# A depthwise convolution on TensorE: contiguous runs of images with shared zero columns, three PSUM banks per convolution

### What does this kernel compute?

```python
qk = conv2d(x, w_qk, b_qk, pad=0)
q, k = jnp.split(qk, 2, axis=1)
v = conv2d(x, w_v, b_v, pad=0)
cape = conv2d(v, w_cape, b_cape, pad=2, groups=DIM)
q = im2cswin(conv2d(q, w_q5, b_q5, pad=2, groups=DIM) + cape)
k = im2cswin(conv2d(k, w_k5, b_k5, pad=2, groups=DIM) + cape)
...
return windows2img(out, H_SP, W_SP, H, W) + cape
```

### What does the change do?

The operand tiles become one run of 32 images of 32 columns with one zero column between neighbours, and one more at each end. A convolution is cut by images, not by halves: parts of 12, 10 and 10 images, that is 396, 330 and 330 columns with their zero columns, one PSUM bank each. PSUM holds two convolutions at a time, not three; the operand slots stay three, and TensorE's loop is unrolled over six. VectorE takes a result in three pieces. The load of filter rows is issued as two transfers of 64 partitions, not as one of 128. Semaphore counts follow.

```diff
+    BANKS = 2
+    PARTS = ((0, 12), (12, 22), (22, IMAGES))
...
-        xh = [sb(f"b_xh{i}", [P, IMAGES, WP + 2], F32R) for i in range(SLOTS)]
-        xl = [sb(f"b_xl{i}", [P, IMAGES, WP + 2], F32R) for i in range(SLOTS)]
+        xh = [sb(f"b_xh{i}", [P, 2 + IMAGES * (WP + 1)], F32R) for i in range(SLOTS)]
+        xl = [sb(f"b_xl{i}", [P, 2 + IMAGES * (WP + 1)], F32R) for i in range(SLOTS)]
...
-        ps = ctx.enter_context(nc.psum_tensor("b_ps", [P, SLOTS, 2, 512], F32))
+        ps = ctx.enter_context(nc.psum_tensor("b_ps", [P, BANKS, len(PARTS), 512], F32))
...
-            return t[:, :, 1:WP + 1].rearrange("p b (h w) -> p b h w", h=2)
+            return view(t[:, :], 1, [[WP + 1, IMAGES], [WH, 2], [1, WH]])
...
-                src = bass.AP(tensor=row.tensor, offset=row.offset, ap=[[1, PW], [U5, HEIGHT], [1, HEIGHT * U5]])
-                pool.dma_start(t5[r][:, :], src).then_inc(t_landed[r], 16)
+                for u in range(PW):
+                    src = bass.AP(tensor=row.tensor, offset=row.offset + u, ap=[[U5, HEIGHT], [1, HEIGHT * U5]])
+                    pool.dma_start(t5[r][u * HEIGHT:(u + 1) * HEIGHT, :], src).then_inc(t_landed[r], 16)
...
-                for h in range(2):
-                    at = lambda t: view(raw[t][:, :], (h * C8 + c) * WH, [[2 * C8 * WH, IMAGES], [1, WH]])
-                    src = ps[:, p, h, :].rearrange("p (b w) -> p b w", w=WH)
+                for n, (b0, b1) in enumerate(PARTS):
+                    at = lambda t: view(raw[t][:, :], b0 * 2 * C8 * WH + c * WH,
+                                        [[2 * C8 * WH, b1 - b0], [C8 * WH, 2], [1, WH]])
+                    src = view(ps[:, p, n, :], 0, [[WP + 1, b1 - b0], [WH, 2], [1, WH]])
...
-            with pe.Fori(0, CG * STEPS // SLOTS) as m:
-                n = m * SLOTS
-                for p in range(SLOTS):
-                    pe.wait_ge(lo, n * 2 + 2 * (p + 1))
-                    pe.wait_ge(done, n * 2 + 2 * (p + 1))
+            with pe.Fori(0, CG * STEPS // (BANKS * SLOTS)) as m:
+                n = m * (BANKS * SLOTS)
+                for j in range(BANKS * SLOTS):
+                    p, q = j % SLOTS, j % BANKS
+                    pe.wait_ge(lo, n * 2 + 2 * (j + 1))
+                    pe.wait_ge(done, n * 3 + 3 * (j + 1))
...
-                        for h in range(2):
-                            cols = slice(1 + h * WH - d, 1 + (h + 1) * WH - d)
-                            last = matmul3(pe, ps[:, p, h, :], th[p][:, wt], tl[p][:, wt],
-                                           xh[p][:, :, cols], xl[p][:, :, cols], start=d == 0, stop=d == 1)
+                        for k, (b0, b1) in enumerate(PARTS):
+                            src = slice(1 + b0 * (WP + 1) - d, 1 + b1 * (WP + 1) - d)
+                            last = matmul3(pe, ps[:, q, k, 0:(b1 - b0) * (WP + 1)], th[p][:, wt], tl[p][:, wt],
+                                           xh[p][:, src], xl[p][:, src], start=d == 0, stop=d == 1)
```

More of the change, by code:

```diff
@@ L569, in store @@
             def store(n, g, k):
-                sp.wait_ge(done, g * (2 * STEPS) + (2 * C8 * (k + 1) + 2 * SLOTS))
+                sp.wait_ge(done, g * (3 * STEPS) + (3 * C8 * (k + 1) + 3 * BANKS))
                 sp.sem_inc(passed, 1)
@@ L594, in _ @@
             load("v0", 0)
-            sp.wait_ge(t_landed[RING - 1], 16)
+            sp.wait_ge(t_landed[RING - 1], 32)
             load("q", 0)
@@ L609, in _ @@
             for t in xh + xl:
-                for w in (0, WP + 1):
-                    pool.memset(t[:, :, w:w + 1].bitcast(F32), 0.0).then_inc(cleared, 1)
+                for o, z in ((0, IMAGES + 1), (1 + IMAGES * (WP + 1), 1)):
+                    pool.memset(view(t[:, :], o, [[WP + 1, z]]).bitcast(F32), 0.0).then_inc(cleared, 1)
             def load(n, r):
                 row = a["w5"][bass.ds(n, 1), :]
-                src = bass.AP(tensor=row.tensor, offset=row.offset, ap=[[1, PW], [U5, HEIGHT], [1, HEIGHT * U5]])
-                pool.dma_start(t5[r][:, :], src).then_inc(t_landed[r], 16)
+                for u in range(PW):
+                    src = bass.AP(tensor=row.tensor, offset=row.offset + u, ap=[[U5, HEIGHT], [1, HEIGHT * U5]])
+                    pool.dma_start(t5[r][u * HEIGHT:(u + 1) * HEIGHT, :], src).then_inc(t_landed[r], 16)
             for r in range(RING):
@@ L635, in _ @@
                     act.wait_ge(prod, gg * (2 * STEPS) + (j + 1))
-                    act.wait_ge(t_landed[r], gg * (16 * 2 * STEPS // RING) + 16 * (j // RING + 1))
+                    act.wait_ge(t_landed[r], gg * (32 * 2 * STEPS // RING) + 32 * (j // RING + 1))
                     act.activation(matrices(th[p][:, :]), toeplitz_rows(t5[r]), ACT.Copy).then_inc(hi, 1)
@@ L641, in _ @@
         def _(dve):
-            dve.sem_inc(done, 2 * SLOTS)
+            dve.sem_inc(done, 3 * BANKS)
             dve.wait_ge(b_landed, 16)
@@ L656, in take @@
             def take(gg, j):
-                (tile, c), p = place(j), j % SLOTS
+                (tile, c), p = place(j), j % BANKS
                 dve.wait_ge(prod, gg * (2 * STEPS) + (j + SLOTS + 1))
@@ L661, in take @@
                 if tile[0] != "v":
-                    dve.wait_ge(done, gg * (4 * STEPS) + (2 * (j // STEPS * STEPS + c + 1) + 2 * SLOTS))
-                for h in range(2):
-                    at = lambda t: view(raw[t][:, :], (h * C8 + c) * WH, [[2 * C8 * WH, IMAGES], [1, WH]])
-                    src = ps[:, p, h, :].rearrange("p (b w) -> p b w", w=WH)
+                    dve.wait_ge(done, gg * (6 * STEPS) + (3 * (j // STEPS * STEPS + c + 1) + 3 * BANKS))
+                for n, (b0, b1) in enumerate(PARTS):
+                    at = lambda t: view(raw[t][:, :], b0 * 2 * C8 * WH + c * WH,
+                                        [[2 * C8 * WH, b1 - b0], [C8 * WH, 2], [1, WH]])
+                    src = view(ps[:, p, n, :], 0, [[WP + 1, b1 - b0], [WH, 2], [1, WH]])
                     if tile[0] == "v":
```

### What does the profiler show before the change?

The page is one execution under the profiler, slowest core; times in us unless marked ns, Lnnn a source line. Parts: engine busy times, 40 slices in busy tenths (PEclk is TensorE's granted clock), DMA queues, the critical chain, the costliest instruction groups (busy, mean ns, idle before and its releaser), DMA issues. The chain is left out here.

```text
span 14057.3 us, 230568 instructions
## 1 busy us (share of the span) xinstructions
PE 13382.5 (95%) x75776; PEld 11097.1 (79%) x75776; DVE 10912.7 (78%) x14129; ACT 8450.3 (60%) x11182; POOL 4846.6 (34%) x3804
## 2 busy tenths in 40 slices
PE   6988889999999899999999999969999999999999
PEld 5888866666666677777777777759999999999999
DVE  4444456666666588888888888879999999999999
ACT  5887843333333377777777777745555555555555
POOL 1111111111111166666666666633333333333332
PEclk9999999999999999999999999989999999999999
DMA  6999986776677655555555555534444444444443
GB/s 157 240 230 237 238 250 238 252 253 241 232 241 241 215 136 136 137 141 143 142 143 137 136 136 139 144 107 129 121 120 126 128 126 128 114 128 126 127 127 89
DMA packets 2103363, 2329.41 MB, mean 166 GB/s; under 512 B 212738, under 2 KB 1991746, under 8 KB 2044226
## 3 DMA queue, kind: packets, MB, share of 16 engines
q1 hardware_dynamic: 1860354, 1839.83, 44.8%
q0 software_dynamic: 242688, 486.86, 16.2%
HBM read 1507.09 MB, written 817.40 MB: 165 GB/s over the span
## 5 line engine op out<-in xcount | busy, mean ns | idle before, releaser
L77 PE MATMUL e_ps<-e_xh,e_th 128*128 128x480 f32 (+7 forms) x8640 | 2947.0, 341 | 68.6 <-DVE e_xl L1417 68.6
L79 PE MATMUL e_ps<-e_xh,e_tl 128*128 128x480 f32 (+7 forms) x8640 | 2955.5, 342 | 0.0
L78 PE MATMUL e_ps<-e_xl,e_th 128*128 128x480 f32 (+7 forms) x8640 | 2948.4, 341 | 0.0
L1064 DVE TENSOR_REDUCE c_nmax<-c_ps_s 128x2 f32<-128x512 f32 x2048 | 1407.7, 687 | 762.8 <-PE c_ps_s L919 710.0
L1024 ACT ACTIVATE c_prob<-c_ps_s,c_nmax 128x256 f32<-128x256 f32 x4096 | 1718.1, 472 | 407.1 <-DVE c_nmax L1064 379.7
L77 PEld LDWEIGHTS e_ps<-e_xh,e_th 128*128 128x128 f32 x8640 | 1621.8, 188 | 154.3 <-DVE e_xl L1417 70.1
L1355 POOL TENSOR_TENSOR e_g<-e_t 128x3777 f32<-128x3777 f32 x192 | 1245.3, 6486 | 1432.2 <-DVE e_xl L1417 1403.2
L78 PEld LDWEIGHTS e_ps<-e_xl,e_th 128*128 128x128 f32 x8640 | 1624.1, 188 | 86.9
L79 PEld LDWEIGHTS e_ps<-e_xh,e_tl 128*128 128x128 f32 x8640 | 1622.4, 188 | 80.6
L77 PE MATMUL b_ps<-b_xh,b_th 128*128 128x512 f32 x3456 | 1510.8, 437 | 177.1 <-DVE b_xl L652 177.1
L637 ACT ACTIVATE b_th<-b_t 128x384 fp32r<-128x384 f32 x576 | 519.8, 903 | 1908.2 <-PE b_ps L79 1478.4
(11 more groups left out here) (150 smaller groups left out, 27560.9 us busy)
## 6 DMA issues: line engine op xcount, KB each, us to landing
e_t<-kpad POOLq DMA_DIRECT2D x384, 944.8 KB, 10.5
b_t<-in_w POOLq DMA_DIRECT2D x576, 192.0 KB, 12.0
q<-a_tok SPq DMA_DIRECT2D x64, 1536.0 KB, 17.9
k<-a_tok SPq DMA_DIRECT2D x128, 768.0 KB, 12.4
v<-a_tok SPq DMA_DIRECT2D x64, 1536.0 KB, 15.4
b_raw_v<-v SPq DMA_DIRECT2D x24, 4096.0 KB, 27.3
b_raw_q<-q SPq DMA_DIRECT2D x24, 4096.0 KB, 15.6
b_raw_k<-k SPq DMA_DIRECT2D x24, 4096.0 KB, 28.3
```

Of the source, the lines that this page charges most:

```text
L77: pe.matmul(out, w_hi, x_hi, start=start, stop=False)
L78: pe.matmul(out, w_hi, x_lo, start=False, stop=False)
L79: return pe.matmul(out, w_lo, x_hi, start=False, stop=stop)
L1064: dve.tensor_reduce(nmax[:, h, :], ps_s[:, h % 2, :].rearrange("p (b t) -> p b t", b=2), AX.X, ALU.max, negate=True).then_inc(maxed, 1)
```

### How fast was the old version?

| what | value |
|---|---|
| median of three runs | 14179.71 us (14161.61 to 14189.93) |
| the profiled execution: own time, span | 14058.98 us, 14057.3 us |
| mean granted TensorE clock, as a share of full | 0.981 |
| depthwise stage, first matmul to last | 1880.6 to 4828.4 us |
| a 500 us stretch of it (2500 to 3000): PE, DVE, ACT busy | 479.0, 326.4, 181.1 us |
| the same stretch: DMA share, granted clock | 0.72, 0.98 |
| PE idle before line 77 in this stage, released by `b_xl` of VectorE | 177.1 us |
| one take of a bank of 512 by VectorE (lines 668, 670) | 0.75 us |
| one low part of matrices, of images (lines 649, 652) | 0.85 us, 1.22 us |
| one load of filter rows `b_t`, issued by GpSimd | 192 KB, 12.0 us to landing |

### What did the forecast say?

TensorE, busy some 95%, was taken to set the depthwise stage's pace. About 220 us saved, less 80 allowed for stalls, left 140 off the known 14179.71 us: 14,040 us predicted, range 13,930 to 14,130.

### Faster or slower?

Run time went down by 2.8%.

The changed kernel took 13788.49 us (median of 4 runs, 13780.07 to 13794.26) against 14184.82 us before: a ratio of 0.9723, 95% interval 0.9706 to 0.9739, that is 396 us less. The forecast was 140 us less than the 14179.71 us known then.

What follows compares the result with a forecast made beforehand.

Steps and rivals of the forecast that it cites:

- A convolution shrinks from 4.77 to 4.39 us, 220 us in all: Depthwise stage, TensorE: 27 matmuls at 0.184 and 0.152 us replace eighteen at 0.265, 0.38 us less for each of 576 convolutions.
- The 32 pieces of 16 columns: Depthwise matmuls' right-hand side: its broken stream was taken to explain 0.265 us per 512 columns, against 0.21 per 448 contiguous.
- VectorE has the slack for three takes, and two result buffers suffice: Depthwise stage: a third take costs VectorE some 0.2 us per convolution, against over 1 us slack; result j-2 is taken in time.
- The strongest way to the other side: Depthwise matmuls: pitch unrelated to pieces, 4.92 us per convolution, 85 us more, about 14,265 us; slower was given 0.06.
- Stalls grow, 80 us are given back: Depthwise filter loads: eight buffers cover about 35 us, not 38; each stall grows up to 3 us, slower clock returns; 80 allowed.

### Why the prediction had the mechanism of the matmuls right and the total wrong

The main cause of the outcome is twofold, and each part is measured. Loading the filter rows by two transfers of 64 partitions takes TensorE's stalls away: with that alone the depthwise stage took 2754 in place of 2948 us, and the kernel, timed on one chip, 13852.1 in place of 14035.88. What made the old load slow was the outermost dimension of two in its source: one transfer with the same two source dimensions exchanged did as well (2755 us). Reading contiguous runs makes the matmuls faster: with both the stage took 2531 us, 223 less again. Alone, the new matmuls were worth 64 us of the stage's 417, and 50 us of the kernel's time on one chip.

- *A convolution shrinks from 4.77 to 4.39 us, 220 us in all.* Right. With the new load in both, and TensorE's few waits taken off, the average went from (2754 - 4.5) / 576 = 4.77 us to (2531 - 10.7) / 576 = 4.38, that is 0.40 x 576 = 229 us. The rows of another stage, whose operand was contiguous, gave the price of 330 and 396 columns to 0.01 us.
- *The 32 pieces of 16 columns, in which a matmul read its operand, are the price.* Right: the old matmuls reading one run of 512 columns fell from 0.265 to 0.234 us. It is not a price per piece, though: with 16 pieces of 32 columns it was 0.244. The Trainium skill, page "SBUF — State Buffer", section "Door 1: The DMA port swizzle", says that reads pay for each new line of 16 bytes that they cross into. By that (the tiles taken to start on such a line) the unshifted matrix, whose pieces of 64 bytes all start off a line and touch five, should be slower than the shifts by -1 and 1, where every other piece touches four. The trace before has no such step of a size that explains the 0.031 us: in convolutions without a stall its matmuls start 0.266 us apart on average for the unshifted matrix and 0.265 and 0.264 for the other two. What in a broken stream costs the time stays open.
- *VectorE has the slack for three takes, and two result buffers suffice.* Right: TensorE waited 10.7 us in ten waits in the whole stage, and VectorE still waited some 0.9 us for each result (1.46 before).
- *The strongest way to the other side: a pitch of 0.517 ns per column that stays.* It did not happen: the changed kernel's 4.37 us for 9504 columns are 0.46 ns.
- *Stalls grow, 80 us are given back.* This step failed, and it is the whole miss. The kernel before lost time because filter matrices landed late. The step took the shorter lookahead (eight matrices of 4.39 us in place of 4.77) and left out that the diff also changes the load that arrived late: it put the two transfers at nothing, without a reason. The stalls did not grow. TensorE's waits within the stage fell from 141 to 11 us (36.5 of the 177 us that it quotes are the wait before the stage's first matmul), and the granted clock rose from 0.96 to 1.00. With the new load alone this was worth 194 us of the stage, 136 of them waits and the other 58 matmuls at the slower clock, and 184 us by the timed runs. So about 190 us were gained where 80 were booked as lost, some 270 us of error. The mechanism that the step described is real: with the old load under the new matmuls the waits within the stage rose to 275 us, the granted clock fell to 0.94, and the kernel gained only 50 us. There the stalls took back 229 - 64 = 165 us, so that even for the old load 80 were too few.
- The gain of the two parts is not a sum: 64 and 194 us alone, 417 together. With the old load the DMA rate was 243 GB/s under the old matmuls and 247 under the new (2100 to 4300 us), and some 97 convolutions were done from 3000 to 3500 us with either. So the matrices' arrival, more than the matmuls, set the stage's pace, and a faster TensorE could use little of its own until the load was mended.

### What carries over to other kernels?

When the profile shows an engine waiting on a DMA, look for every line of the diff that changes that DMA's form, even one that moves the same bytes, and put a price on it: here the order of two source dimensions was worth 193 us of the stage, 177 by a single timed run. This load was faster with the long dimension of its source outermost. And where a matmul's moving operand is cut into short pieces, compare its pitch with one of contiguous columns in the same trace; longer pieces already gave back most of the loss here (13640.53 us with whole images of 32 columns, 13628.37 with one run and extra zero columns, on one chip, one run each: a difference of 0.1%, too small to tell from none).

### What did the runs show of the hardware?

- The price of a broken stream fell faster than the number of pieces: 0.265, 0.244 and 0.234 us for 512 columns in 32, 16 and 1 pieces.
- One transfer of 192 KB landed in 12.0 us at the median and 47.6 at worst with its source's outermost dimension two, and in 6.2 and 15.0 us with the same two dimensions exchanged; its issue on GpSimd fell from 789 to 588 ns. The profile pages of the kernel before, of the one with two transfers (the changed kernel), and of the exchanged one have for it:

```profile
L617 POOL DMA_DIRECT2D b_t<-in_w x576 | 453.9, 789 | 2472.4 <-DVE b_tl L649 2168.6
```

```profile
L622 POOL DMA_DIRECT2D b_t<-in_w x1152 | 595.1, 517 | 1917.5 <-DVE b_tl L654 1807.0
```

```profile
L617 POOL DMA_DIRECT2D b_t<-in_w x576 | 336.5, 588 | 2394.0 <-DVE b_tl L649 2361.3
```

- The same projection code took 1869 to 1881 us in seven traces, of two chips at least, and 2023 us in one, with its DMA engines near 100% busy at 221 to 223 and at 204 GB/s (0 to 1860 us). What made the difference is not shown.
